# Last row of the rim sums on VectorE, and image statistics moved to the end of the convolution, in a ViT tower kernel

**Trace summary.** One profiled execution on the slowest core, in us unless ns is written; L12 is line 12 of the kernel. 1 busy time (PEld: TensorE's weight loads), 2 busy tenths in 40 slices (PEclk: granted clock), 3 DMA queues, 4 the chain that ended last, 5 costly groups with the idle time before them and its releaser, 6 DMA issues.

```text
span 1454.9 us, 31173 instructions
## 1 busy us (share of the span) xinstructions
PE 1419.2 (98%) x10945; PEld 986.4 (68%) x10945; DVE 1223.4 (84%) x2592; ACT 1105.7 (76%) x1880; POOL 284.9 (20%) x285
## 2 busy tenths in 40 slices
PE   7999999999999999999999999999999999999998
PEld 5665667676676677676676677676676677676665
DVE  7887798888888888988888888988888888987777
ACT  5344678787878888787878888787878888787766
POOL 1124042130301212131301212131301212130100
PEclk9999899999999999999999999999999999999989
DMA  8796142433333242433333242433333242433320
GB/s 252 175 245 137 51 110 35 116 48 106 48 106 48 53 98 31 115 48 106 48 106 48 58 96 29 117 47 106 48 106 48 63 90 29 118 46 99 52 84 11
DMA packets 39763, 122.76 MB, mean 84 GB/s; under 512 B 5680, under 2 KB 6192, under 8 KB 37552
## 3 DMA queue, kind: packets, MB, share of 16 engines
q0 software_dynamic: 21312, 53.03, 24.1%
q1 hardware_dynamic: 18272, 69.28, 13.2%
q10 hardware_dynamic: 144, 0.01, 0.0%
HBM read 68.98 MB, written 47.70 MB: 80 GB/s over the span
## 4 chain that ended last, share of the span: by engine, by line
PE 75%; DVE 12%; issue 6%; DMA 5%; ACT 2%; DVEq 0%; SPq 0%; ACTq 0%; POOLq 0%
PE pair L1105 25%; PE pair L1070 22%; PE pair L838 9%; PE pair L825 4%; DVE area L1548 3%; PE pair L1016 3%; DMA area<-gate_scratch 2%; PE pair L1004 2%; PE pair L933 2%; PE pair L989 2%; DVE area L1561 1%; DMA area<-area 1%; PE pair L964 1%; ACT area L681 1%; DMA gate_scratch<-gt_t 1%
## 5 line engine op out<-in xcount | busy, mean ns | idle before, releaser
L676 ACT ACTIVATE area<-pair,pack_b_sb 128x680 f32<-128x680 f32 x512 | 423.3, 827 | 182.1 <-PE pair L1070 182.0
L1548 DVE TENSOR_TENSOR area<-area 128x680 f16<-128x680 f32 x512 | 454.1, 892 | 104.9 <-ACT area L681 99.1
L1070 PE MATMUL pair<-area,ws 128*128 128x340 f16 x3072 | 531.8, 308 | 5.1 <-ACT area L676 2.6
L1105 PE MATMUL pair<-area,ws 128*128 128x340 f16 x3072 | 526.4, 307 | 7.4 <-DVE area L1561 4.7
L1105 PEld LDWEIGHTS pair<-area,ws 128*128 128x128 f16 x3072 | 289.6, 97 | 161.2 <-DVE area L1561 28.0
L1070 PEld LDWEIGHTS pair<-area,ws 128*128 128x128 f16 x3072 | 292.9, 97 | 155.1 <-ACT area L676 7.8
L681 ACT ACTIVATE area<-pair,pack_b_sb 128x680 f16<-128x680 f32 x384 | 315.7, 822 | 0.0
L507 POOL DMA_DIRECT2D tower_out<-area x120 | 106.8, 890 | 925.3 <-DVE area L1561 909.5
L1561 DVE SCALAR_TENSOR_TENSOR area<-pair,pack_b_sb,area 128x340 f32<-128x340 f32 x256 | 133.9, 565 | 9.8 <-PE pair L1105 8.6
L642 ACT ACTIVATE area<-pair,nbias,root 85x85 f32<-85x85 f32 (+1 forms) x256 | 112.3, 467 | 0.2
L464 POOL TENSOR_TENSOR area<-area 128x680 f16<-128x680 f32 x56 | 89.1, 1598 | 45.3 <-ACT area L605 43.0
(11 more groups left out here) (239 smaller groups left out, 1757.5 us busy)
## 6 DMA issues: line engine op xcount, KB each, us to landing
tower_out<-area POOLq DMA_DIRECT2D x120, 340.0 KB, 4.5
area<-gate_scratch SPq DMA_DIRECT2D x16, 1360.0 KB, 9.9
area<-gate_scratch SPq DMA_DIRECT2D x16, 1020.0 KB, 7.2
area<-cells SPq DMA_DIRECT2D x16, 392.0 KB, 7.2
area<-cells POOLq DMA_DIRECT2D x14, 392.0 KB, 6.7
area<-area POOLq DMA_DIRECT2D x14, 392.0 KB, 6.4
area<-gate_scratch SPq DMA_DIRECT2D x16, 340.0 KB, 4.5
tower_out<-ht SPq DMA_DIRECT2D x15, 340.0 KB, 2.3
```

Source lines behind the costliest of these rows:

```text
L676: nc.scalar.activation(two(hid[slot % NHID]), halves(hid_ps[slot % 2]), ACT.Gelu_apprx_tanh, bias=col(COL_B1 + slot)).then_inc(hid_ready, 1)
L1070: last = mm(hid_ps[slot % 2][:, j, 0:TH], lhs[:, w], rhs[:, j * TH:(j + 1) * TH], start=(i == 0), stop=(i == 2))
L1105: last = mm(eo_ps[:, j, 0:TH], lhs[:, w], rhs[:, j * TH:(j + 1) * TH], start=(m % CH == 0 and i == 0), stop=(m % CH == CH - 1 and i == 2))
L1548: v.tensor_tensor(hl[slot % NPART], hid[slot % NHID], hh[slot % NPART], ALU.subtract).then_inc(hlo_ready, 1)
```

**Old kernel.**

- median of three runs: 1449.69 us (1449.68 to 1451.97)
- profiled execution, its own time: 1456.65 us
- its span in the profile: 1454.9 us
- mean granted TensorE clock: 0.991
- busy share PE, DVE, ACT, POOL: 98%, 84%, 76%, 20%
- last rim and sum transfers issued by GpSimd: 121.63 to 124.42 us
- sums reduced on VectorE (L1286 to L1304): 135.80 to 140.98 us
- folds 6 and 7 on TensorE (L792): 136.71 to 138.59 us
- image statistics on TensorE (L834): 143.61 to 143.98 us
- first maxima on VectorE (L1437): from 142.10 us
- first normalisation on VectorE (L1445): from 148.99 us

**Task.**

```python
def _L0_tok_ref(x, gamma, beta, W, b):
    lu, ru, ld, rd = _shifts(x)
    concat = jnp.concatenate((x, lu, ru, ld, rd), axis=1)
    mean = jnp.mean(concat, axis=(1, 2, 3), keepdims=True)
    var = jnp.var(concat, axis=(1, 2, 3), keepdims=True)
    normed = (concat - mean) * jax.lax.rsqrt(var + EPS)
    normed = normed * gamma[None] + beta[None]
    y = jax.lax.conv_general_dilated(normed, W, window_strides=(PATCH, PATCH), padding='VALID', ...)
    y = y + b[None, :, None, None]
...
h = _L0_tok_ref(x, ...)                        # 169 patches of 128
h = concatenate([cls_tok, h])                  # 170 tokens per image
h = h + _L0_attn_ref(_layernorm(h), ...)       # a graph convolution with relu, and a projection
h = h + _L0_ffn_ref(_layernorm(h), ...)        # attention in 2 heads, causal; then 8 gated experts
```

**Patch.** The last row's contribution to the two rims comes from two VectorE additions out of buffers on chip, where two accumulating DMA transfers of 392 KB brought it. The statistics' matmul moves from the attention (behind both scores) to the position behind the last point, before folds 6 and 7, and its result goes to the free half of hid_ps[1]. The moments and the first step of the factors stand before the last two remainders; the remaining two steps stand behind the second maxima. The key scaling (`kn`) moves from position 65 to 68, and several folds' copies move by one or three positions.

```diff
-        "cast": 62, "kn": 65}
+        "cast": 62, "kn": 68}
...
+STATS_AT = 64
...
-FOLD_HI = {0: 26, 1: 31, 2: 37, 3: 41, 4: 56, 5: 60, 6: 70, 7: 73}
-FOLD_LO = {0: 36, 1: 36, 2: 42, 3: 46, 4: 64, 5: 65, 6: 69, 7: 70}
+FOLD_HI = {0: 26, 1: 31, 2: 37, 3: 41, 4: 56, 5: 57, 6: 70, 7: 73}
+FOLD_LO = {0: 36, 1: 36, 2: 42, 3: 46, 4: 65, 5: 66, 6: 70, 7: 71}
...
                 pool.dma_start(sum_x, cells1[a], accum_op=ALU.add).then_inc(xsum_done, 16)
-                if a == NP:
-                    pool.dma_start(rim_x, cells1[a], accum_op=ALU.add).then_inc(rim_step, 16)
...
                 pool.dma_start(sum_sq, sq1[a % 2], accum_op=ALU.add).then_inc(sqsum_done, 16)
-                if a == NP:
-                    pool.dma_start(rim_sq, sq1[a % 2], accum_op=ALU.add).then_inc(rim_step, 16)
...
                 if e >= 2:
                     pe.wait_ge(fold_lo, e - 1)
+                if e == E - 1:
+                    pe.wait_ge(img_step[1], 3)
...
-                if b == 2 and not later:
-                    pe.wait_ge(img_step[1], 3)
+                if b == 0 and not later:
+                    pe.wait_ge(tok_done, 2 * NP)
...
                     for m in range(NB // 2):
                         scores(g, m, later)
-                    pe.wait_ge(tok_done, 2 * NP)
-                    image_stats(1, BZ, eo_ps[:, 1, 0:2 * BZ])
...
                 chain(n)
+                if n == STATS_AT:
+                    pe.wait_ge(fold_lo, E - 2)
+                    image_stats(1, BZ, hid_ps[1][:, 1, 0:2 * BZ])
...
+            def rims_rest():
+                dve.wait_ge(xrow_in, 32)
+                dve.wait_ge(xsq_done, NP + 2)
+                v.tensor_tensor(rim_x, rim_x, row1[NP % R1], ALU.add).then_inc(rim_step, 1)
+                v.tensor_tensor(rim_sq, rim_sq, sq1[NP % 2], ALU.add).then_inc(rim_step, 1)
...
-                    dve.wait_ge(rim_step, 32)
+                    dve.wait_ge(rim_step, 2)
...
-            def image_factors(part, n, b0):
+            def image_factors(part, n, b0, rounds=range(3)):
...
-                for k in range(3):
+                for k in rounds:
...
                     maxima(g, 0)
-                    image_moments(1, BZ, eo_ps[:, 1, 0:2 * BZ])
                     maxima(g, 1)
-                    image_factors(1, BZ, BA)
+                    image_factors(1, BZ, BA, range(1, 3))
...
+            rims_rest()
             for n in LATE:
                 if n in DVE_SUMS:
                     sums_rest(DVE_SUMS[n])
                 chain(n)
+                if n == LATE[4]:
+                    image_moments(1, BZ, hid_ps[1][:, 1, 0:2 * BZ])
+                    image_factors(1, BZ, BA, range(1))
```

More of the change, by code:

```diff
@@ L1315, in image_moments @@
                 v.tensor_tensor(var, ps[:, n:2 * n], half, ALU.subtract).then_inc(step, 1)
-            def image_factors(part, n, b0):
+            def image_factors(part, n, b0, rounds=range(3)):
                 mean, var, root, half = (stats[part][:, (k + 2) * n:(k + 3) * n] for k in range(4))
                 scale, shift, step = img[:, b0:b0 + n], img[:, B + b0:B + b0 + n], img_step[part]
[L1321 to L1325, removed]
-                for k in range(3):
+                if 0 in rounds:
+                    dve.wait_ge(step, 3)
+                    v.tensor_scalar(var, var, EPS_TOK, None, ALU.add).then_inc(step, 1)
+                    dve.wait_ge(step, 4)
+                    v.tensor_scalar(root.bitcast(I32), var.bitcast(I32), -0.5, float(RSQRT_SEED),
+                                    ALU.mult, ALU.add).then_inc(step, 1)
+                for k in rounds:
                     dve.wait_ge(step, 5 + 3 * k)
@@ L1332, in image_factors @@
                     v.scalar_tensor_tensor(scale if k == 2 else root, half, 1.5, root, ALU.add, ALU.mult).then_inc(step, 1)
-                dve.wait_ge(step, 14)
-                v.scalar_tensor_tensor(shift, mean, -1.0, scale, ALU.mult, ALU.mult).then_inc(step, 1)
-                dve.wait_ge(step, 15)
+                if 2 in rounds:
+                    dve.wait_ge(step, 14)
+                    v.scalar_tensor_tensor(shift, mean, -1.0, scale, ALU.mult, ALU.mult).then_inc(step, 1)
+                    dve.wait_ge(step, 15)
             def gammas(n):
```

**Forecast.** VectorE was taken to set the time between 130 and 151 us; 2.2 us gained there should reach the end, with most likely nothing from the clock, giving 1447.2 us, range 1442.8 to 1450.5 us.

**After the run.** Change in run time: -0.17%.

| | before | changed |
|---|---|---|
| median of 13 executions of each | 1451.42 us (1449.23 to 1455.01) | 1448.41 us (1446.76 to 1450.28) |
| ratio | | 0.9983, 95% interval [0.9975, 0.999] |
| span of the profiled execution | 1454.9 us | 1446.6 us |
| its mean granted TensorE clock | 0.991 | 0.996 |

A forecast was written before the change was run, and what follows sets the result against it.

The forecast's parts named there:

- most likely the low clock stays: Granted clock at half between 152 and 164 us: expected to remain, as TensorE's new gaps sum to nearly the same.
- a clock that stays up: Alternative to half clock between 152 and 164 us: if the low clock goes, up to 4 us more are gained.
- 2.2 us gained: VectorE starts normalising the first image at 146.8 us instead of 149.0 us, removing most of the TensorE wait.
- the rim additions: Two VectorE additions, about 1.8 us, fall into its idle time before the key scaling; sums begin near 132 us.
- its slow case: New TensorE wait behind the convolution halves the clock for some 6 us of work, additions slow: 1455 us, chance 0.07.
- TensorE's wait for the sums: TensorE finishes the convolution near 136.8 us and waits about 1 us for sums ending near 138 us.
- two transfers free nothing beyond letting the sums start early: Two fewer DMA transfers give nothing on the path except an early start of the image sums, near 132 us.
- normalising starts with the exponentials' end and not behind the factors: VectorE's maxima and factors end at 146.6 us, so normalising starts at the exponentials' end, 146.8 us instead of 149.0.

**Why the prediction was right on the time and wrong on two steps.**

The forecast was 1447.2 us, 2.5 us less; measured were 1448.41 us and, by the ratio, 2.5 us less. That the sum came out was luck: the forecast had 2.2 us of path and most likely nothing of the clock, the runs show 0.7 to 1.1 us of path and about 2 us of clock, and the two errors cancelled.

**The main cause** is TensorE's granted clock, about 2 us of the 2.5 us; the shorter way to the first transposes gives the rest. The kernel before leaves TensorE idle for 2.2 us and again for 2.3 us between the end of the convolution and the first transposes, and in all three profiles of kernels with that order (two of the kernel before, one with only the rims changed) its granted clock then fell to half, 1.2 GHz, for a stretch of varying length. With those gaps filled by matmuls that compute nothing new, and nothing else changed, the work from the convolution's last matmuls to the gates took 31.74 us instead of 37.70, 34.55 and 33.09 us, and the kernel ran 0.14% faster, [0.02%, 0.26%]. The changed kernel leaves gaps of 2.49 and 0.66 us (2.17 and 0.66 us in a second profile), kept the full clock there both times, and took 31.01 and 30.69 us; filling its gaps as well brought 0.3 us (1448.75 to 1448.44 us). So of the gain about 2 us is likely clock, with 0.3 to 3.8 us possible by the interval, and 0.7 to 1.1 us is path; together they meet the measured 2.5 us (3.2 us by a second comparison, 0.9978) within their intervals. The granted clock of whole executions says the same: 0.9946 on average for 19 of the kernel before, 0.9958 for 10 of the changed one on the same chip, an estimated 1.7 us of 1450 us.

The Trainium skill, page "TensorE: Matmul & The Clock Gate", section "HAM oscillation — how this bites in real kernels", describes waits between pieces of matmul work that take the clock down, so that the next piece starts slow. These traces agree in kind, with a granted clock of 0.52 from 152 to 166 us behind the gaps and 1.00 where they were filled. In the section's case TensorE waits for DMA; here it waits for VectorE. Not every such wait did it here: the changed kernel's 2.49 us left the clock at 1.00.

**The step "most likely the low clock stays" was wrong.** It rested on TensorE's new gaps summing to nearly the same as the old ones. That did not fit the rest of the forecast: if TensorE does the same work and reaches the transposes 2.2 us earlier, its gaps there must sum to some 2.2 us less. Measured, the sum fell from 2.19 + 2.27 = 4.46 us to 2.49 + 0.66 = 3.15 us, and the low clock went with it. Which of the two gaps decides, or whether their sum does, isn't shown: in one profile of the kernel before the clock fell about the first, in another behind the second. With the second gap at 1.66 us and the first at 2.65 us (the factors in one piece again) one profile kept the full clock, but ten executions had a mean clock of 0.9950 on average, about that of the kernel before on the same chip, 0.9948. The forecast priced a clock that stays up at up to 4 us; the first profile lost 6.0 us to it (37.70 against 31.74 us), executions in the middle about 2 us.

**The step "2.2 us gained" ahead of the transposes was wrong in size: 0.84 us.** The mis-sized term is the rim additions, priced at 1.8 us by a row of 1568 elements that took 1.79 us with GpSimd at rest. They took 1.92 and 1.38 us, 3.2 us together, because they run while GpSimd splits weights: each ended 0.83 us behind the end of the GpSimd instruction that ran when it began (129.63 behind 128.80 us, 130.93 behind 130.10 us), so it seems to have done its own work only from there. The first of them took 0.97 us in the kernel before with only the rims changed, where GpSimd's instruction had only 0.12 us left when it began; it ended 0.85 us behind that. The forecast named slower additions beside GpSimd's splits, but only in its slow case and not in its sum. The products ahead of them show the same, 5.73 us for four, where one took 0.91 us a few microseconds earlier with GpSimd free. TensorE's wait for the sums was 2.49 us instead of 1 us, and the maxima began 1.2 us later instead of on time. The 1.4 us by which the additions were mis-sized is as long as what is missing between 0.84 and 2.2 us. That it came through one for one isn't shown: with both additions left out the transposes came 1.66 us earlier, for 3.2 us less on VectorE.

The Trainium skill, page "SBUF — State Buffer", section "SBUF: two separate sides", says that VectorE, in an operation with two inputs in SBUF, and a GpSimd operation that reads SBUF take a shared pair of ports in turn and whole instructions at a time. The traces agree, by the ends given above and by the durations: the same addition took 0.97, 1.38 or 1.92 us.

**The step "two transfers free nothing beyond letting the sums start early" was right, as far as the runs show.** Taken away alone they brought nothing clear of noise (0.9991 [0.9979, 1.0003]), and the first transposes came 16.59 us behind the start of the convolution's last matmuls, as before; put back into the new order they delayed the sums by 1.1 us, the clock fell behind the longer wait, and the whole gain was gone (1.0001 [0.9988, 1.0014]).

**The step that normalising starts with the exponentials' end and not behind the factors was right in kind.** VectorE waited 0.24 us for ScalarE's exponentials there; they were themselves some 1.3 us later than forecast, with the maxima. With the factors in one piece again the first transposes came 1.2 us later, and the gain was gone too (1.0 [0.9984, 1.0015]).

**The forecast's way to a slower kernel, a low clock right behind the convolution, did not come** with a wait of 2.49 us. It did come with the last row's part of the rims put back on the two transfers, with a wait of 3.22 us: two folds took 3.12 us instead of 2.17 us. Its other half, additions slowed by GpSimd, did come.

**What to carry to other kernels.**

Compare a stretch between two marks that both kernels share, and look at the granted clock in it before explaining anything by the path: here the profiles differed by 8.3 us, the times by 2.5 us, and the path by 0.8 us. A gap of TensorE costs more than its own length when the clock falls behind it: here two gaps of 2.2 us were followed by 1.4 to 6.0 us of lost time. Where the trace shows that, fill the gap, even with matmuls that compute nothing, and measure (0.14% here); where the clock stays up, filling brought only 0.3 us, within noise. Price an operation on VectorE by a row that ran beside the same GpSimd work: an idle slot of 3.8 us took additions of "1.8 us" that lasted 3.2 us.

**What the hardware showed that was not expected.**

- The length of the low-clock stretch varies from one execution of the same kernel to the next: 37.70 against 34.55 us between the marks. It likely makes much of the kernel before's wide spread in such comparisons (1449.5 to 1455.4 us in one set of 26): the ten executions there under 1451 us had a mean clock of 0.995 or 0.996, the eight above 1453 us 0.991 to 0.995, 0.993 or less in six of them. A mean clock doesn't say in which stretch it was lost.
- At 12 to 16 us the clock was at half for a while in most profiles, of either kernel (0.50 and 0.66 in the first profile of before; 0.58 in the second of the changed one; 1.00 in its first), and S moved with it: 132.15 to 132.72 us in the three profiles with 1.00 there, 133.80 to 135.16 us in the other seven.
- From 1370 to 1400 us the granted clock was 0.83 in seven of the ten profiles and 0.89 in three, and those three have the shortest stretches behind the gates (1281.75, 1282.05 and 1282.18 us; the others 1282.51 to 1284.15 us).
- The changed kernel without the rim additions had five times within 1.7 us of each other and gained more than its path gives, at a mean clock of 0.996 to 0.998. Why its clock was higher isn't explained.
